# Item products per sample as one fp32 matmul of 28 columns in a column tile of 32, copied to X for four quadrants at once

## The edit

The items are kept in E as plain fp32, once. Each sample has a matmul of its own: its 32 item slots are stationary, at a column tile of 32 (four samples in the four column tiles, each to its own 32 partitions of PSUM), and its first 28 slots are moving. A gram step holds 8 groups of 4 samples where it held 4, so a unit has two steps instead of four, and VectorE alone copies one step's results to X for all four quadrants in one instruction. X holds item j and item j+14 side by side, and a fwd transpose takes both (14 transposes in 4 steps, where 27 in 7 were). Since nothing is a sum of two halves any more, the pairs go from PSUM straight to Z: ScalarE copies those of items below 14, VectorE the others; R is gone. The order of the pairs in Z, and of the first top layer's weights on the host, follows.

```diff
@@ -56,7 +56,8 @@
 S = 4
 GRAM_M = (S - 1) * ITEM_PITCH + ITEMS
 COLS = ITEMS - 1
-GRAM_N = S * ITEM_PITCH
+HALF_ITEMS = ITEMS // 2 + 1
+GRAM_N = 2 * HALF_ITEMS
 
 
 CHUNK = 4
@@ -67,12 +68,13 @@
 WIDTH = [min(CHUNK, LOADS - CHUNK * k) for k in range(CHUNKS)]
 FULL = RUN * QUADS
 BOTTOM = TABLES
-GROUPS = 4
+GROUPS = 8
 GRAMS = UNIT // (S * GROUPS)
-FWDS = -(-ITEMS // CHUNK)
+FWDS = -(-HALF_ITEMS // CHUNK)
 PAIR_TILES = 3
-PAIR_COLS = [(23, 26), (19, 23), (15, 19), (11, 15), (7, 11), (5, 7), (3, 5), (0, 3)]
-PAIR_SLOTS = sum((b - a) * (ITEMS - 1 - a) for a, b in PAIR_COLS)
+PAIR_COLS = [[(0, 2), (2, 4), (14, 18)], [(4, 6), (6, 8), (18, 22)], [(8, 12), (22, 26)], [(12, 14)]]
+PAIR_RECTS = [r for step in PAIR_COLS for r in step]
+PAIR_SLOTS = sum((b - a) * (ITEMS - 1 - a) for a, b in PAIR_RECTS)
 PAIR_ROWS = [P, P, PAIR_SLOTS + 1 - 2 * P]
 
 
@@ -91,13 +93,23 @@
 
 def pair_at(lo):
 
-    return sum((b - a) * (ITEMS - 1 - a) for a, b in PAIR_COLS if a > lo)
+    before = PAIR_RECTS[:[a for a, _ in PAIR_RECTS].index(lo)]
+    return sum((b - a) * (ITEMS - 1 - a) for a, b in before)
 
 
 def fwd_columns(f):
 
-    top = ITEMS - CHUNK * f
-    return range(max(0, top - CHUNK), top)
+    return range(CHUNK * f, min(CHUNK * (f + 1), HALF_ITEMS))
+
+
+def fwd_rects(f, lane):
+
+    return [(a, b) for a, b in PAIR_COLS[f] if a // HALF_ITEMS == lane]
+
+
+def last_fwd(k, lane):
+
+    return max(f for f in range(FWDS) for a, _ in fwd_rects(f, lane) if pair_at(a) < P * (k + 1))
 
 
 def unit_segment(U):
@@ -119,7 +131,7 @@
     units = range(FIRST_UNIT[seg], FIRST_UNIT[seg] + SEG_UNITS[seg])
     steps = [("chunk", units[0], k) for k in range(CHUNKS)]
     for U in units[1:]:
-        steps += [st for k in range(CHUNKS) for st in (("chunk", U, k), ("gram", U - 1, k))]
+        steps += [st for k in range(CHUNKS) for st in [("chunk", U, k)] + ([("gram", U - 1, k // 2)] if k % 2 else [])]
     return (steps + gram_steps(units[-1]))[AHEAD if seg > 0 else 0:]
 
 
@@ -188,7 +200,7 @@
 
 
 
-HEAD_FRONT = [3, 5, 8, 10, 11, 11, 13, 13, 15, 15, 16, 16, 18, 18, 20, 20, 22, 22, 23, 23, 25, 25, 27, 27]
+HEAD_FRONT = [3, 5, 8, 10, 11, 13, 13, 15, 16, 16, 18, 20, 20, 22, 23, 23, 25, 27, 27]
 HEAD_RAW = [9, 12, 14, 16, 23]
 HEAD_SPLIT = [24, 26]
 
@@ -202,8 +214,8 @@
     if n == SEGS:
         return halves(b)
     steps = weave(b[:18], front_steps(n), LEAD)
-    steps += halves(b[18:19]) + fwd_steps(n, 0, 2)
-    steps += halves(b[19:20])[:1] + fwd_steps(n, 2, 5) + b[19:20] + fwd_steps(n, 5, 7) + b[20:21]
+    steps += halves(b[18:19]) + fwd_steps(n, 0, 1)
+    steps += halves(b[19:20])[:1] + fwd_steps(n, 1, 2) + b[19:20] + fwd_steps(n, 2, 3) + b[20:21] + fwd_steps(n, 3, 4)
     steps += [("x0", n)] + back_steps(n, 0, 1) + b[21:22] + back_steps(n, 1, 2)
     steps += ahead_steps(n + 1) + b[22:] + back_steps(n, 2, 3)
     return with_splits(steps) if seg == 0 else steps
@@ -234,7 +246,9 @@
 
 def emptied_by(step):
 
-    return "A" if step[0] == "fwd" else "B"
+    if step[0] == "chunk" or step[0] == "fwd" and not fwd_rects(step[2], 1):
+        return "A"
+    return "AD"
 
 
 def number_steps():
@@ -245,7 +259,7 @@
         if st[0] in ("chunk", "fwd", "back"):
             tp_at[st] = len(tp_at) + 1
             a += 1
-            d += emptied_by(st) == "B"
+            d += "D" in emptied_by(st)
             tp_a[tp_at[st]], tp_d[tp_at[st]] = a, d
         elif st[0] in ("bottom", "block"):
             blk_at[st] = len(blk_at) + 1
@@ -297,15 +311,14 @@
         bias4 = sb("bias4", [1, 1], F32)
 
         G = sb("G", [P, TABLES * D], F32)
-        E = sb("E", [P, 2, P, ITEM_PITCH], F32R)
-        X = sb("X", [P, SEG_UNITS[0] * UNIT // S, ITEMS], F32)
-        R = sb("R", [P, ITEMS, S, ITEMS], F32)
+        E = sb("E", [P, 2 * UNIT, ITEM_PITCH], F32)
+        X = sb("X", [P, HALF_ITEMS, 2, SEG_UNITS[0] * UNIT // S], F32)
         Z = sb("Z", [P, S, PAIR_SLOTS + 1], F32)
         ident = sb("ident", [P, P], F32)
         idx_all = sb("idx_all", [P, UNITS * LOADS], I32)
 
         tp = ctx.enter_context(nc.psum_tensor("tp", [P, 2, 512], F32))
-        gp = ctx.enter_context(nc.psum_tensor("gp", [P, 2, GROUPS, 2, GRAM_N], F32))
+        gp = ctx.enter_context(nc.psum_tensor("gp", [P, 2, 2 * GROUPS, ITEM_PITCH], F32))
         mp = ctx.enter_context(nc.psum_tensor("mp", [P, 2, 512], F32))
 
 
...
@@ -440,16 +452,19 @@
             src = segment_out(seg).rearrange("d (s j g) -> d j g s", s=S, j=SEG_UNITS[seg])
             return src[:, U - FIRST_UNIT[seg]]
 
-        def item0_views(U):
-
-            return (*(E[:, h, unit_items(U), BOTTOM].rearrange("d (g s) -> d g s", s=S) for h in range(2)), item0_source(U))
-
-        def gram_views(s, U, h):
-
-            rows = ITEM_PITCH if s < S - 1 else ITEMS
+        def gram_views(U, h):
+
             q = UNIT // S * (U - FIRST_UNIT[unit_segment(U)]) + GROUPS * h
-            at_s = slice(s * ITEM_PITCH, s * ITEM_PITCH + ITEMS)
-            return X[32 * s:32 * s + rows, q:q + GROUPS], gp[32 * s:32 * s + rows, h % 2, :, :, at_s]
+            return (X[0:GRAM_M, :, :, q:q + GROUPS].rearrange("p j l q -> p q l j"),
+                    gp[0:GRAM_M, h % 2, 0:GROUPS, 0:GRAM_N].rearrange("p q (l j) -> p q l j", l=2))
+
+        def pair_views(st, lane, a, b):
+
+            _, seg, f = st
+            rows, first, w, at = WIDE[seg] // S, fwd_columns(f)[0] + lane * HALF_ITEMS, ITEMS - 1 - a, pair_at(a)
+            src = tp[lane * rows:(lane + 1) * rows, tp_bank(st), (a - first) * P:(b - first) * P].rearrange(
+                "q (n s m) -> q s n m", s=S, m=ITEM_PITCH)
+            return (Z[0:rows, :, at:at + (b - a) * w].rearrange("q s (n m) -> q s n m", m=w), src[:, :, :, a + 1:ITEMS])
 
         def tp_bank(st):
             return (TP_AT[st] - 1) % 2
@@ -458,8 +473,7 @@
 
             src = tp[:, tp_bank(("chunk", U, k)), 0:WIDTH[k] * P]
             first, width = RUN * k, min(RUN, TABLES - RUN * k)
-            hi, lo = (E[:, h, unit_items(U), first:first + width] for h in range(2))
-            return hi, lo, src.rearrange("d (p i) -> d p i", i=width)
+            return E[:, unit_items(U), first:first + width], src.rearrange("d (p i) -> d p i", i=width)
 
         def out_tiles(b):
 
@@ -546,30 +560,16 @@
                     U, k = a
                     if k == 0 and U > 1:
                         act.wait_ge(gp_done, GRAMS * (U - 1))
-                    if k == CHUNKS - 1:
-                        seg = unit_segment(U)
-                        tile = (BASE[seg] + WIDE[seg] - 1) // TILE
-                        act.wait_ge(block_emptied, BLK_AT["bottom", tile, 6])
-                        hi, _, src = item0_views(U)
-                        act.activation(hi, src, ACT.Copy, scale=0.5).then_inc(item0_hi, 1)
                     act.wait_ge(tp_done, TP_AT[st])
-                    hi, _, src = chunk_views(U, k)
-                    act.activation(hi, src, ACT.Copy, scale=0.5).then_inc(tp_act, 1)
-                elif kind == "gram":
-                    U, h = a
-                    act.wait_ge(gp_done, GRAMS * U + h + 1)
-                    for s in range(S):
-                        dst, src = gram_views(s, U, h)
-                        act.activation(dst, src[:, :, 0], ACT.Copy).then_inc(gp_act, 1)
+                    dst, src = chunk_views(U, k)
+                    act.activation(dst, src, ACT.Copy).then_inc(tp_act, 1)
                 elif kind == "fwd":
                     seg, f = a
-                    if seg > 0 and f == 0:
-                        act.wait_ge(pairs_added, FWDS * seg)
                     act.wait_ge(tp_done, TP_AT[st])
-                    rows, cols = WIDE[seg] // S, fwd_columns(f)
-                    src = tp[0:rows, tp_bank(st), 0:len(cols) * P].rearrange("q (n s m) -> q n s m", s=S, m=ITEM_PITCH)
-                    act.activation(R[0:rows, cols[0]:cols[-1] + 1], src[:, :, :, 0:ITEMS], ACT.Copy,
-                                   scale=2.0).then_inc(tp_act, 1)
+                    for lo, hi in fwd_rects(f, 0):
+                        dst, src = pair_views(st, 0, lo, hi)
+                        last = act.activation(dst, src, ACT.Copy)
+                    last.then_inc(tp_act, 1)
                 elif kind == "back":
                     seg, k = a
                     act.wait_ge(tp_done, TP_AT[st])
...
@@ -639,31 +636,22 @@
                 elif kind == "chunk":
                     U, k = a
                     if k == CHUNKS - 1:
-                        dve.wait_ge(item0_hi, U + 1)
-                        hi, lo, src = item0_views(U)
-                        minus_twice(lo, src, hi).then_inc(item0_lo, 1)
-                    dve.wait_ge(tp_act, TP_A[TP_AT[st]])
-                    hi, lo, src = chunk_views(U, k)
-                    minus_twice(lo, src, hi).then_inc(tp_dve, 1)
+                        seg = unit_segment(U)
+                        tile = (BASE[seg] + WIDE[seg] - 1) // TILE
```

(70 more changed lines are left out.)

## What the kernel has to compute

```python
x = numerical_input                                  # 2048 x 13
for w, b in bot_params:                              # 13 -> 512 -> 256 -> 128
    x = relu(x @ w.T + b)
bottom = x
emb = vmap(lambda tbl, idx: tbl[idx])(emb_tables, categorical_inputs.T)   # 26 tables of 12500 x 128
concat = concatenate([bottom[:, None, :], transpose(emb, (1, 0, 2))], axis=1)   # 2048 x 27 x 128
inter = einsum('bnd,bmd->bnm', concat, concat)       # 27 x 27 products per sample
ti, tj = tril_indices(27, -1)
y = concatenate([bottom, inter[:, ti, tj], pad], axis=1)                  # 128 + 351 + 1
for w, b in top_params[:-1]:                         # 480 -> 1024 -> 1024 -> 512 -> 256
    y = relu(y @ w.T + b)
return y @ w.T + b                                   # -> 1
```

## Baseline

| Kernel before | |
|---|---|
| median of the timed runs | 636.82 us |
| the profiled execution, and its span | 636.22 us, 634.4 us |
| mean granted TensorE clock | 0.976 |
| busy: TensorE matmul, weight load, VectorE, ScalarE, GpSimd | 590.3, 560.4, 431.8, 364.7, 410.7 us |
| TensorE matmul busy in 228 to 292 us (64.00 us) | 63.54 us |
| TensorE matmul busy in 0 to 92 us | 59.56 us |
| gathers, 416 on GpSimd | 408.0 us, 981 ns each |
| fp32r matmul of 256 columns, 512 item products among them | 279 to 302 ns each, pipelined |
| ScalarE: copies to X, 512 | 128.4 us |
| VectorE: adds to X, 512; second term of E, 128 | 135.8 us; 75.0 us |

### Its profile

One profiled execution on the slowest core, in us unless ns is written; L12 is line 12 of the kernel. 1 busy time (PEld: TensorE's weight loads), 2 busy tenths in 40 slices (PEclk: granted clock), 3 DMA queues, 4 the chain that ended last, 5 costly groups with the idle time before them and its releaser, 6 DMA issues.

```text
span 634.4 us, 12796 instructions
## 1 busy us (share of the span) xinstructions
PE 590.3 (93%) x4688; PEld 560.4 (88%) x4688; DVE 431.8 (68%) x1237; ACT 364.7 (57%) x1020; POOL 410.7 (65%) x425
## 2 busy tenths in 40 slices
PE   1888749998999999999999999999999999999997
PEld 0566538998999999999899989999999999998997
DVE  4676866888777767777676768676776677675322
ACT  4788855776566555655566646555655555654211
POOL 6777777777777777777777777777777777300000
PEclk9988958998999999999999999999999999999999
DMA  4443692299837983599439972898279835873390
GB/s 128 134 123 107 181 350 55 56 367 397 317 113 251 325 315 115 175 329 324 174 102 316 324 261 51 300 332 316 55 241 329 314 117 162 313 278 122 138 366 28
DMA packets 30706, 139.57 MB, mean 220 GB/s; under 512 B 8851, under 2 KB 9107, under 8 KB 18355
## 3 DMA queue, kind: packets, MB, share of 16 engines
q1 hardware_dynamic: 17332, 111.46, 48.4%
q0 software_dynamic: 13312, 27.29, 15.4%
HBM read 126.12 MB, written 12.59 MB: 219 GB/s over the span
## 4 chain that ended last, share of the span: by engine, by line
PE 80%; POOL 7%; ACT 5%; issue 3%; DVE 3%; DMA 3%; ACTq 0%; POOLq 0%
PE mp L717 21%; PE mp L719 20%; PE mp L718 20%; PE gp L822 9%; POOL G L423 6%; PE tp L806 5%; PE tp L831 4%; ACT staged L503 2%; DMA G<-tables,idx_all 2%; DMA raw<-wstream 1%; PE tp L842 1%; ACT R L571 1%; ACT X L563 1%; DVE B L589 1%; ACT A L506 0%
## 5 line engine op out<-in xcount | busy, mean ns | idle before, releaser
L423 POOL DMA_INDIRECT G<-tables,idx_all x416 | 408.0, 981 | 134.1 <-issue 118.8
L503 ACT ACTIVATE staged<-mp,biases 128x256 f32<-128x256 f32 (+1 forms) x200 | 100.1, 500 | 160.5 <-PE mp L719 155.7
L563 ACT ACTIVATE X<-gp 32x108 f32<-32x108 f32 (+1 forms) x512 | 128.4, 251 | 57.5 <-PE gp L822 47.9
L653 DVE TENSOR_TENSOR X<-gp,X 32x108 f32<-32x108 f32 (+1 forms) x512 | 135.8, 265 | 21.3 <-ACT X L563 14.3
L822 PE MATMUL gp<-E 128*123 128x256 f32 x512 | 85.6, 291 | 11.5 <-DVE E L592 9.2
L717 PE MATMUL mp<-B,W 128*128 128x256 f32 (+1 forms) x272 | 81.3, 299 | 2.3 <-DVE B L589 1.1
L592 DVE SCALAR_TENSOR_TENSOR E<-E,tp 128x512 fp32r<-128x512 f32 (+1 forms) x128 | 75.0, 586 | 11.8 <-ACT E L557 9.5
L822 PEld LDWEIGHTS gp<-E 128*123 128x123 f32 x512 | 70.1, 189 | 14.1 <-DVE E L592 7.9
L719 PE MATMUL mp<-B,W 128*128 128x256 f32 (+1 forms) x272 | 76.3, 280 | 0.0
L718 PE MATMUL mp<-B,W 128*128 128x256 f32 (+1 forms) x272 | 76.2, 280 | 0.0
L717 PE MATMUL mp<-A 128*128 128x256 f32 x256 | 75.0, 293 | 0.0
(11 more groups left out here) (87 smaller groups left out, 1285.5 us busy)
## 6 DMA issues: line engine op xcount, KB each, us to landing
Wring<-w_split SPq DMA_DIRECT2D x42, 1024.0 KB, 5.8
A<-w_split SPq DMA_DIRECT2D x42, 1024.0 KB
G<-tables,idx_all POOLq DMA_INDIRECT x416
raw<-wstream SPq DMA_DIRECT2D x12, 512.0 KB, 6.1
w_split<-Wring SPq DMA_DIRECT2D x6, 1024.0 KB, 8.6
w_split<-A SPq DMA_DIRECT2D x6, 1024.0 KB, 8.8
raw<-wt SPq DMA_DIRECT2D x5, 512.0 KB, 3.9
raw<-xt SPq DMA_DIRECT2D x2, 384.0 KB, 3.9
```

The lines of the kernel that those rows point to most:

```text
L423: pool.indirect_dma_start(loaded(U, j), None, tables, bass.IndirectOffsetOnAxis(idx_all[:, at:at + 1], 0)).then_inc(gathered[U % 2][k], 16)
L503: last = act.activation(staged[:, (ns - 1) % 2, 0:w], mp[:, mp_bank(st), 0:w], ACT.Relu, bias=biases[:, col:col + 1])
L563: act.activation(dst, src[:, :, 0], ACT.Copy).then_inc(gp_act, 1)
L653: last = dve.tensor_tensor(dst, src[:, :, 1], dst, ALU.add)
```

## Forecast, written ahead of the run

The prediction took TensorE to bound the kernel, with GpSimd's gathers setting the pace in the head. It summed 637 - 10 (products) - 10 (forward transposes) - 2 (copies) + 3 (mode changes) to about 618 us, range 600 to 672.

## On the chip

The kernel now needs 1.4% less time.

The changed kernel takes 627.06 us (median of 4 runs, 626.78 to 627.48), the kernel before 636.81 us beside it: a ratio of 0.9857 (95% interval 0.9833 to 0.9882), about 10 us faster. The profiled execution took 627.20 us, with a span of 625.4 us, against 634.4.

The account below looks back on a forecast made before the run.

Parts of the forecast that it names:

- What bounds the kernel: From about 165 us on TensorE is busy nearly without a gap; relieving ScalarE and VectorE pays only in the head.
- Tiles side by side: Product steps: four samples in four column tiles cost at most about 98 ns, against 117 ns before; 10 us less.
- The rival of the prediction: Product steps: column tiles don't overlap, 2048 products at 49 ns take 100 us instead of 60; near 667 us; slower 0.34.
- Changes of the array's mode: Around 64 product steps: switching the array's mode costs perhaps 3 us in all.
- Forward transposes: On TensorE: from 27 to 14 a segment at 94 ns each, 104 fewer, 10 us less.
- GpSimd: Gathers: a segment's 52 need 51 us against TensorE's 64, so GpSimd does not become the limit.
- the shorter copies: In the head and between forward and back steps: shorter copies give perhaps 2 us.

## Looking back

### Why the prediction was right in direction and wrong in size

**Main cause.** The change made the kernel 9.75 us faster (636.81 to 627.06 us, ratio 0.9857), and the gain is that of the halved forward transposes, not of the cheaper products. With every forward transpose issued twice (28 a segment, where 27 were before and 14 after) the kernel took 634.5 us, so 7.5 of the 9.75 us were given back, and its segments took 68.0 us, no less than the 67.6 of the kernel before. The new products gave nothing net: the 10 us that they save between themselves over the eight segments, TensorE loses at the edges of the 64 steps in which it goes into and out of the column tiles, 0.19 us each, 12 us in all.

**What bounds the kernel: right.** The prediction said that TensorE bounds it from the second segment on, and that relief of ScalarE and VectorE is worth little. They lost 144 and 197 us of busy time, and the span 9 us. With 30 of 416 gathers left out the changed kernel's segment period was 66.3 us, against 66.5 with all: not the gathers, but TensorE's own work sets it, and behind 162 us TensorE waits for no gather in either.

**Tiles side by side: right, the size in part by luck.** The prediction had four samples in the four column tiles share about the pitch of one small matmul, 98 ns, against 117 ns before, for 10 us less. In four even segments the product steps fell from 30.95 to 25.97 us, which is 10 us over eight, 101 ns for four samples. But that is a mean of two kinds of steps: undisturbed they take 0.69 us, 86 ns for four samples, which would have given 18 us; more than half of them have a stop of up to 0.2 us inside, whose cause stays open, and these cost 4 us in four segments. That the tiles overlap was shown by sending 8 samples in a row to the same tile: a step of 32 samples then took 1.84 us instead of 0.69 to 0.9, and the kernel 681 us. The rival of the prediction, tiles that do not overlap, 49 ns a sample and 667 us, comes true with that order, and more: 1.84 us is 57 ns a sample. The Trainium skill, "TensorE: Matmul & The Clock Gate", Part 3 (packing small matmuls), says that matmuls in different tiles run concurrently; the trace agrees, with about 9 ns from record to record in different tiles and 29 ns in the same one.

**Changes of the array's mode: the step that failed.** The prediction gave the changes into and out of the column tiles, around 64 product steps, 3 us in all, with no row behind it. They cost 12. The last layer matmul ahead of a product step holds TensorE for 0.21 us and the first one behind it for 0.22 us, where each takes 0.12 us otherwise: 0.19 us a step, 12 us over 64 steps. With steps of 16 samples, twice as many for the same products, each of the 128 steps again had an edge on both sides, and the kernel took 638.6 us, 12 us more; the sum inside the steps did not grow (24.6 us in four segments, against 26.0), as the shorter steps have no stops. So 9 us of the forecast gain were lost in this term, and the cheaper products were cancelled by it. The price could have been read before the change: the kernel before loses the same 0.21 and 0.22 us around its back transposes, which use 64 rows of the array, and 64 times that is 12 us. The transposes of gathered rows, fp32 too but on the full array, lose nothing, so it is not the number format. Whether short matmuls on the full array would lose it was not tried. By the Trainium skill, "TensorEngine Tiling (Array Packing)", Key Properties, changing the tiling mode, and not just the tile, drains TensorE. The trace fits that, with 0.19 us for both ways together, but does not show the drain as such.

**Forward transposes: right, and a little more.** 104 fewer at 94 ns were to give 10 us. In four segments they fell from 12.08 to 5.35 us, 13.5 us over eight; the back transposes took 1.5 us more over eight.

**GpSimd: a wrong number under a right conclusion, and a loss that was missed.** The prediction took a gather's own 0.98 us and had 51 us for a segment's 52, far under TensorE's 64. The 64 us were the length of the stretch that it had read, not a segment, which took 67.6 us before. The gathers start 1.285 us apart, 0.30 us of it between them, so a segment's take 66.8 us, level with TensorE's 66.5. In the even stretch that costs nothing. Ahead of it it does: TensorE ended the head 5.7 us earlier and then ran into the gathers. It waited 4.8 us at 126 us, worked for 6 us at the lower clock (granted 0.50 in 126.3 to 132.2 us), and the first segment took 75.9 us instead of 71.2. With the 30 gathers left out the changed kernel took 618.96 us, its first segment 68.7 us; the kernel before, thinned in the same way, took 637.1 us, no less than with all. So the gathers' pace hid some 8 us of the change's gain, and the two errors together, 9 us of mode changes and about 5 us given back in the first segment, are partly balanced by the head (5.7 us, where 2 were forecast) and by the forward transposes (13.5 us, where 10 were). That the thinned kernel lands at the forecast 618 us is a coincidence.

**The sum, with what was measured.** By stretches, in the profiled executions: head 5.7 us less, first segment 4.7 more, the six even segments 6.5 less, the rest 1.5 less, which is the 9.0 us of span; 9.75 were timed. In the prediction's terms, from four even segments doubled: products 10 us less, edges of steps 12 more, forward transposes 13.5 less, back transposes 1.5 more, other layer matmuls 2 more, 8 less together; what the gathers cost ahead of the even stretch and what the shorter copies give in the head come on top and nearly cancel (1 us less). The doubled terms reach into the head and the first segment too, so this second sum is a rough one.

### What to carry to other kernels

When small matmuls go into column tiles between matmuls of the full array, price the way in and out once per switch, not per matmul, and make the steps as long as other limits allow (here 64 samples a step were slower than 32): 0.19 us was a quarter of what the step's 32 products took. Such an edge may already stand in the trace around some other step that uses part of the array: look for the starts of its neighbours, not only at its own pitch. Order the matmuls so that neighbours lie in different tiles. The pitch of a queue is the distance between starts in the timeline, not the mean length of its instructions; two engines whose pitches are level will trade an early gain for a later wait.

### What the runs showed of the hardware that was not expected

- An fp32 product of 32 by 28 columns shows as two matmul records. In four column tiles in turn the steps grow by 9 ns a record (0.39 us for 32, 0.69 for 64, 1.22 for 128 where undisturbed), in the same tile they take 29 ns.
- A layer matmul ahead of a step in column tiles loses 0.09 us to the next start, the first one behind it 0.10 us. Back transposes, which use 64 rows of the array, have the same edges in both kernels; fp32 transposes of 128 by 128 have none.
- One step of 128 such records a unit was 14 us slower in all than two of 64 (632.9 against 618.96 us, both with the 30 gathers left out): most steps took 1.75 us instead of 1.22, and three ended in a stop of about 2 us that no wait explains. None was slow behind the last gather. The cause stays open.
- After 4.79 us without work the granted clock was 0.50 for the next 6 us, and the layer matmuls started 0.21 us apart instead of 0.12, so the wait cost more than its length.
